# Packed inputs, new instruction orders, and the second attention's values as whole fp32 products

## The edit

The host lays out all inputs but gamma and beta in one flat array, block by block, so that each load is one contiguous stretch per partition, and joins Wk0 and the zero-padded context into one block `head`; x comes as two halves, gamma and beta as one array. The order of the loads is new: x before Wv0. The values of the second attention are computed by `whole` from the raw context and weights; the rounding of ctx and Wv to high parts on ScalarE and the subtractions for the low parts on GpSimd are gone, with their tiles. Attend is cut into its tail products and its main products, which stand apart in the order. The root of the layer norm goes from GpSimd (power of -0.5) to ScalarE (Sqrt, with a small activation ahead of it) and VectorE (reciprocal). The orders of all four engines are new.

```diff
+BLOCKS = (("head", KD * D + KD * JZ), ("wq0", KD * D), ("x0", N), ("x1", N), ("wv0", KD * D), ("wk0", KD * HALF),
+          ("wq0_cols", KD * HALF), ("wk1", KD * HALF), ("wv0_cols", KD * HALF), ("wv1_cols", KD * HALF),
+          ("wq1_cols", KD * HALF), ("mask", J), ("wo0", PAIRS // 2 * D), ("wo1", PAIRS // 2 * D))
+WIDTH = dict(BLOCKS)
+FIRST_COL = {name: sum(w for _, w in BLOCKS[:at]) for at, (name, _) in enumerate(BLOCKS)}
+ROWS_WIDTH = sum(WIDTH.values())
...
     "tensor": """
-        warm, keys0, values0_main, mix, values0_tail, scores0 0, scores0 1, scores0 2, scores0 3, keys 0,
-        turn0 0, turn0 1, turn0 2, turn0 3, keys 1, keys 2, y 0, y 1, values_tail, keys 3, queries 0,
-        queries 1, scores 0 0, queries 2, scores 0 1, keep, scores 1 0, queries 3, scores 1 1, scores 2 0,
...
+        warm, keys0, mix, scores0 0, scores0 1, scores0 2, values0_main, scores0 3, turn0 0, turn0 1,
+        values0_tail, turn0 2, turn0 3, keys 0, y 0, y 1, keys 1, keys 2, keys 3, queries 0, queries 1,
+        values_tail, scores 0 0, scores 0 1, queries 2, queries 3, scores 1 0, scores 1 1, values 0,
+        scores 2 0, scores 2 1, values 1, scores 3 0, scores 3 1, turn 0, keep, scores 4 0, turn 1,
...
     "scalar": """
-        keys0_out, ctx_hi, wq_hi 0, values0_hi, exp0 0, exp0 1, exp0 2, exp0 3, keys_hi 0, wv_hi 0, turn0_hi,
-        keys_hi 1, keys_hi 2, wv_hi 1, wv_hi 2, y_hi 0, y_hi 1, wo_hi 0, wq_hi 1, wo_hi 1, keys_hi 3,
-        queries_hi 0, wq_hi 2, queries_hi 1, values_tail_hi, wv_hi 3, exp 0 0, queries_hi 2, exp 0 1,
-        exp 1 0, queries_hi 3, wq_hi 3, exp 1 1, exp 2 0, values_out 0, exp 2 1, values_out 1, turned_out 0,
...
+        keys0_out, exp0 0, exp0 1, exp0 2, exp0 3, values0_hi, turn0_hi, keys_hi 0, wq_hi 0, y_hi 0,
+        wq_hi 1, y_hi 1, keys_hi 1, keys_hi 2, keys_hi 3, queries_hi 0, wq_hi 2, queries_hi 1, wo_hi 0,
+        values_tail_hi, exp 0 0, exp 0 1, values_tail_twice, exp 1 0, exp 1 1, queries_hi 2, values_out 0,
+        exp 2 0, exp 2 1, values_out 1, queries_hi 3, exp 3 0, exp 3 1, wq_hi 3, turned_out 1, exp 4 0,
...
+        turned_out 12, exp 14 1, attend_hi 4, attend_hi 5, exp 15 0, tail_half_hi 0, exp 15 1,
+        turned_out 14, attend_half_hi 6 0, attend_half_hi 7 0, tail_half_hi 1, turned_out 15, root_table,
+        attend_half_hi 6 1, attend_half_hi 7 1, deviation 0, deviation 1""",
...
     "gpsimd": """
-        wv_lo 0, wq_lo 0, ctx_lo, wv_lo 1, wv_lo 2, wq_lo 1, wv_lo 3, norm 0, wq_lo 2, norm 1, norm 2,
-        norm 3, wo_lo 0, norm 4, norm 5, wq_lo 3, norm 6, norm 7, wo_lo 1, norm 8, norm 9, wo_lo 2, norm 10,
-        norm 11, norm 12, norm 13, wo_lo 3, norm 14, norm 15, rstd 0, rstd 1""",
+        wq_lo 0, wq_lo 1, norm 0, norm 1, wo_lo 0, wq_lo 2, norm 2, wq_lo 3, norm 3, norm 4, norm 5,
+        norm 6, norm 7, wo_lo 1, wo_lo 2, norm 8, norm 9, norm 10, norm 11, wo_lo 3, norm 12, norm 13,
+        norm 14, norm 15""",
 }
 ORDERS = {engine: [(item.split()[0], *map(int, item.split()[1:])) for item in items.split(",")]
           for engine, items in ORDERS.items()}
...
-        if kind in ("queries", "attend", "attend_half"):
-            users[f"job{jobs % 2}"].append((kind, *at))
+        if kind in ("queries", "attend_tail", "attend_half_tail"):
+            users[f"job{jobs % 2}"].append((kind.removesuffix("_tail"), *at))
             jobs += 1
...
         @block.sync
         def _(sp):
-            def by_rows(w):
-                return w.rearrange("(k p) n -> p k n", p=P)
-
-            sp.dma_start(wk0_s[:, :, :], by_rows(wk0)).then_inc(wk0_in, 16)
-            sp.wait_ge(ctx_blank, 1)
-            sp.dma_start(ctx[:, :, 0:J], by_rows(ctxT)).then_inc(ctx_in, 16)
-            sp.dma_start(wq0_s[:, :, :], by_rows(wq0T)).then_inc(wq0_in, 16)
-            sp.dma_start(wv0_s[:, :, :], by_rows(wv0)).then_inc(wv0_in, 16)
-            sp.dma_start(x_cols[:, :, :], xT_v).then_inc(xT_in, 16)
-
-            def half_in(dst, w, n, into):
-                cols = slice(n * HALF, (n + 1) * HALF)
-                sp.dma_start(dst[:, :, cols], by_rows(w)[:, :, cols]).then_inc(into[n], 16)
-
-            half_in(wk_s, wk, 0, wk_in)
-            half_in(wq_raw, wq, 0, wq_in)
-            half_in(wk_s, wk, 1, wk_in)
+            def block_in(dst, name, into):
+                w = WIDTH[name]
+                rows = packed[P * FIRST_COL[name]:P * (FIRST_COL[name] + w)].rearrange("(p w) -> p w", w=w)
+                sp.dma_start(dst, rows).then_inc(into, 16)
+
+            def flat(tile):
+                return tile.rearrange("p a b -> p (a b)")
+
+            block_in(head[:, :], "head", head_in)
+            block_in(flat(wq0_s[:, :, :]), "wq0", wq0_in)
+            for half in range(2):
+                block_in(flat(x_halves[:, half, :, :]), f"x{half}", xT_in[half])
+            block_in(flat(wv0_s[:, :, :]), "wv0", wv0_in)
+            block_in(flat(wk_s[0]), "wk0", wk_in[0])
+            block_in(flat(wq_raw[0][:, :, :]), "wq0_cols", wq_in[0])
+            block_in(flat(wk_s[1]), "wk1", wk_in[1])
+            block_in(flat(wv_s[0]), "wv0_cols", wv_in[0])
+            block_in(flat(wv_s[1]), "wv1_cols", wv_in[1])
+            block_in(flat(wq_raw[1][:, :, :]), "wq1_cols", wq_in[1])
+            block_in(mask[:, :], "mask", mask_in)
             for n in range(2):
-                half_in(wv_s, wv, n, wv_in)
-            half_in(wq_raw, wq, 1, wq_in)
-            sp.dma_start(mask[:, :], causal).then_inc(mask_in, 16)
-            for n in range(2):
-                rows = slice(n * PAIRS // 2, (n + 1) * PAIRS // 2)
-                sp.dma_start(wo_raw[:, rows, :], by_rows(wo)[:, rows, :]).then_inc(wo_in[n], 16)
-            sp.dma_start(gamma_b[:, :], gamma.partition_broadcast(P)).then_inc(affine_in, 16)
-            sp.dma_start(beta_b[:, :], beta.partition_broadcast(P)).then_inc(affine_in, 16)
+                block_in(flat(wo_raw[:, n * PAIRS // 2:(n + 1) * PAIRS // 2, :]), f"wo{n}", wo_in[n])
+            sp.dma_start(flat(affine_b[:, :, :]), affine.partition_broadcast(P)).then_inc(affine_in, 16)
             for t in range(NT):
 
                 sp.wait_ge(result_ready, t + 1)
...
             def split_wq(c):
                 pool.wait_ge(wq_hi, c + 1)
-                cols = slice(c * D, (c + 1) * D)
-                lo(wq_s[1][:, :, cols], wq_raw[:, :, cols], wq_s[0][:, :, cols]).then_inc(wq_lo, 1)
-
-            def split_ctx():
-                pool.wait_ge(ctx_hi, 1)
-                lo(ctx_s[1][:, :, :], ctx[:, :, 0:JM], ctx_s[0][:, :, :]).then_inc(ctx_lo, 1)
-
-            def split_wv(c):
-                pool.wait_ge(wv_hi, c + 1)
-                cols = slice(c * D, (c + 1) * D)
-                lo(wv_parts[1][:, :, cols], wv_s[:, :, cols], wv_parts[0][:, :, cols]).then_inc(wv_lo, 1)
+                cols, part = slice(c * D, (c + 1) * D), slice(c % 2 * D, (c % 2 + 1) * D)
+                lo(wq_s[1][:, :, cols], wq_raw[c // 2][:, :, part], wq_s[0][:, :, cols]).then_inc(wq_lo, 1)
 
...
-            def inverse_deviation(half):
-
-                two = slice(2 * half, 2 * half + 2)
-                pool.wait_ge(moments_ready, 2 * (half + 1))
-                pool.tensor_scalar(var_eps[:, two], mean_var[:, two, 1], EPS, None, ALU.add).then_inc(var_ready, 1)
-                pool.wait_ge(var_ready, half + 1)
-                pool.tensor_tensor(rstd[:, two], var_eps[:, two], minus_half[:, :], ALU.pow).then_inc(rstd_ready, 1)
...
-            def split_wv(c):
-                act.wait_ge(wv_in[c // 2], 16)
-                cols = slice(c * D, (c + 1) * D)
-                copy(wv_parts[0][:, :, cols], wv_s[:, :, cols]).then_inc(wv_hi, 1)
...
+            def root_table():
+
+                act.activation(deviation[:, 0:1], eps[:, :], ACT.Sqrt).then_inc(rooted, 1)
+
+            def deviations(half):
+
+                two = slice(2 * half, 2 * half + 2)
+                act.wait_ge(moments_ready, 2 * (half + 1))
+                if half == 0:
+                    act.wait_ge(rooted, 1)
+                act.activation(deviation[:, two], mean_var[:, two, 1], ACT.Sqrt, bias=eps[:, :])\
+                    .then_inc(deviation_ready, 1)
+
...
+            def inverse_deviation(half):
+
+                two = slice(2 * half, 2 * half + 2)
+                dve.wait_ge(deviation_ready, half + 1)
+                dve.reciprocal(rstd[:, two], deviation[:, two]).then_inc(rstd_ready, 1)
 
...
             def keys_first():
-                pe.wait_ge(wk0_in, 16)
-                pe.wait_ge(ctx_in, 16)
+                pe.wait_ge(head_in, 16)
                 for m in range(KD):
...
             def values(h):
-                pe.wait_ge(ctx_lo, 1)
-                pe.wait_ge(wv_lo, 2 * (h + 1))
+                pe.wait_ge(wv_in[h], 16)
                 free_bank("values", h)
-                product(bank_of("values", h)[:, :], [tuple(c[:, k, :] for c in ctx_s) for k in range(KD)],
```

(122 more changed lines are left out.)

108 lines of the change are left out of this document (45 added, 63 removed).

## The computation

```python
def _L0_xattn_ref(left, right, Wq, Wk, Wv):
    ...
    q = jnp.einsum('bip,pd->bid', left, Wq)
    k = jnp.einsum('bjp,pd->bjd', right, Wk)
    v = jnp.einsum('bjp,pd->bjd', right, Wv)
    d = q.shape[-1]
    scores = jnp.einsum('bip,bjp->bij', q, k) * d ** (-0.5)
    attn = jax.nn.softmax(scores, axis=-1)
    out = jnp.einsum('bis,bsj->bij', attn, v)
    return out + left

def _L1_xattn_ref(Q, K, V, W_Q, W_K, W_V, W_O, ln_gamma, ln_beta):
    ...
    Qh = (Q @ W_Q).reshape(B, Lq, H, D_K).transpose(0, 2, 1, 3)
    Kh = (K @ W_K).reshape(B, Lk, H, D_K).transpose(0, 2, 1, 3)
    Vh = (V @ W_V).reshape(B, Lk, H, D_V).transpose(0, 2, 1, 3)
    scores = jnp.einsum('bhqd,bhkd->bhqk', Qh, Kh) / jnp.sqrt(jnp.float32(D_K))
    mask = jnp.triu(jnp.full((Lq, Lk), NEG_INF, jnp.float32), k=1)
    scores = scores + mask
    attn = jax.nn.softmax(scores, axis=-1)
    ctx = jnp.einsum('bhqk,bhkd->bhqd', attn, Vh)
    ctx = ctx.transpose(0, 2, 1, 3).reshape(B, Lq, H * D_V)
    out = ctx @ W_O
    x = Q + out
    mu = jnp.mean(x, axis=-1, keepdims=True)
    var = jnp.mean(jnp.square(x - mu), axis=-1, keepdims=True)
    return (x - mu) * jax.lax.rsqrt(var + LN_EPS) * ln_gamma + ln_beta
```

## The kernel as it stood

| what | value |
|---|---|
| time, median of three runs | 101.69 us (100.99 to 102.33) |
| time of the profiled execution | 101.14 us |
| its span, slowest core (the others 96.3 to 98.8) | 99.4 us |
| TensorE matmul busy | 86.2 us (87%) |
| ScalarE busy | 66.2 us (67%) |
| VectorE busy | 59.8 us (60%) |
| GpSimd busy | 48.1 us (48%) |
| granted TensorE clock, 8 to 17 us | 0.81 of full |
| TensorE busy, 42 to 60 us / 60 to 80 us | 17.36 of 18 / 20.00 of 20 |
| ScalarE busy, 17 to 25.4 us / 42 to 60 us | 7.92 of 8.4 / 16.37 of 18 |
| HBM read and written | 6.00 MB and 0.52 MB |
| chain of waits: TensorE / DMA / ScalarE / VectorE | 61% / 13% / 10% / 4% |

### One profiled run, no edit

One profiled execution on the slowest core, in us unless ns is written; L12 is line 12 of the kernel. 1 busy time (PEld: TensorE's weight loads), 2 busy tenths in 40 slices (PEclk: granted clock), 3 DMA queues, 4 the chain that ended last, 5 costly groups with the idle time before them and its releaser, 6 DMA issues.

```text
span 99.4 us, 1643 instructions; the slowest of 8 cores (96.3 to 99.4 us)
## 1 busy us (share of the span) xinstructions
PE 86.2 (87%) x526; PEld 67.7 (68%) x526; DVE 59.8 (60%) x143; ACT 66.2 (67%) x213; POOL 48.1 (48%) x62
## 2 busy tenths in 40 slices
PE   5972999498769999999989999999999999999800
PEld 5952959195547977878965589855999649795800
DVE  1000013698956869659794978766777718358581
ACT  5020004899796998989899989967999788371100
POOL 5999000066950145968613994684055582503030
PEclk9999589999999999999999999999999999999998
DMA  1989899995100000000000000000000000000113
GB/s 26 225 133 337 162 242 364 385 309 187 53 0 0 3 3 0 0 0 7 0 0 0 0 0 0 0 7 3 0 3 0 0 0 0 7 0 0 49 56 106
DMA packets 5064, 6.63 MB, mean 67 GB/s; under 512 B 320, under 2 KB 3264, under 8 KB 5056
## 3 DMA queue, kind: packets, MB, share of 16 engines
q1 hardware_dynamic: 5056, 6.53, 22.9%
HBM read 6.00 MB, written 0.52 MB: 66 GB/s over the span
## 4 chain that ended last, share of the span: by engine, by line
PE 61%; DMA 13%; ACT 10%; issue 5%; DVE 4%; SPq 3%; POOLq 1%; DVEq 0%; POOL 0%
PE scores L789 14%; DMA wq_raw<-wq_dram 13%; PE acc L789 12%; PE job L789 9%; PE turned_main L936 8%; PE job L966 6%; PE job L996 2%; PE job L947 2%; PE job L949 2%; ACT pt_tail L406 2%; DVE keys_lo L637 2%; PE turned_main L789 2%; ACT keys_hi L406 2%; ACT v_tail_hi L406 1%; ACT exps L503 1%
## 5 line engine op out<-in xcount | busy, mean ns | idle before, releaser
L354 POOL TENSOR_TENSOR probs<-exps,inv_sums 128x512 f32<-128x512 f32 (+1 forms) x32 | 21.7, 702 | 20.9 <-DVE inv_sums L670 20.8
L503 ACT ACTIVATE exps<-scores,neg_max 128x154 f32<-128x154 f32 x64 | 24.2, 390 | 2.9 <-DVE neg_max L664 1.7
L664 DVE TENSOR_REDUCE neg_max<-scores 128x2 f32<-128x308 f32 x32 | 15.1, 476 | 6.8 <-PE scores L789 6.2
L360 POOL TENSOR_TENSOR cT_lo<-pt_main,cT_hi 128x512 fp32r<-128x512 f32 x4 | 5.1, 1277 | 16.6 <-ACT cT_hi L406 16.6
L503 ACT ACTIVATION_READ_ACCUMULATOR exps<-scores,neg_max 128x1 f32 x64 | 13.0, 204 | 0.0
L789 PE MATMUL scores<-keys_hi,qT_hi 128*128 128x308 f32 x32 | 11.6, 363 | 0.8 <-ACT exps L503 0.6
L789 PEld LDWEIGHTS scores<-keys_hi,qT_hi 128*128 128x128 f32 x32 | 6.1, 190 | 6.1 <-issue 3.4
L936 PE MATMUL turned_main<-ident,probs 128*128 128x128 f32 x64 | 9.8, 276 | 0.2 <-ACT pt_main L406 0.2
L789 PE MATMUL scores<-keys_lo,qT_hi 128*128 128x308 f32 x32 | 9.7, 304 | 0.0
L789 PE MATMUL scores<-keys_hi,qT_lo 128*128 128x308 f32 x32 | 9.7, 303 | 0.0
L936 PEld LDWEIGHTS turned_main<-ident,probs 128*128 128x128 f32 x64 | 7.4, 140 | 2.8 <-issue 2.0
(11 more groups left out here) (136 smaller groups left out, 214.2 us busy)
## 6 DMA issues: line engine op xcount, KB each, us to landing
pt_main<-wk_dram SPq DMA_DIRECT2D x2, 512.0 KB, 11.0
wq_raw<-wq_dram SPq DMA_DIRECT2D x2, 512.0 KB, 13.4
pt_main<-wv_dram SPq DMA_DIRECT2D x2, 512.0 KB, 12.4
wo_raw<-wo_dram SPq DMA_DIRECT2D x2, 512.0 KB, 13.5
x_cols<-xT_dram SPq DMA_DIRECT2D x1, 512.0 KB, 7.9
out_dram<-yT SPq DMA_DIRECT2D x4, 128.0 KB, 1.8
wk_s<-wk_dram SPq DMA_DIRECT2D x1, 256.0 KB, 3.2
wq_s<-wq0T_dram SPq DMA_DIRECT2D x1, 256.0 KB, 6.9
```

What stands on the lines that cost most here:

```text
L354: last = pool.tensor_tensor(dst, exps[:, s % RING, :, first:first + width], inv_sums[:, t, :].unsqueeze(2).broadcast_to([P, HG, width]), A ...
L360: return pool.tensor_tensor(dst, whole, hi.bitcast(F32), ALU.subtract)
L503: last = act.activation(exps[:, s % RING, h, :], bank_of("scores", s, pair)[:, a * J:(a + 1) * J], ACT.Exp, bias=neg_max[:, t, h:h + 1], a ...
L664: dve.tensor_reduce(neg_max[:, t, 2 * pair:2 * pair + 2], two, AX.X, ALU.max, negate=True)\
```

## Timing with the edit

The kernel now needs 9.3% less time.

The changed kernel took 94.41 us as the median of four executions (92.36, 92.44, 96.38 and 96.70), beside 102.01 us for the kernel before on the same occasion. The two executions at 92.4 us over the four of before give a ratio of 0.907 (95% interval 0.895 to 0.919).

The account below looks back on a forecast made before the run. ScalarE was taken to bound the kernel from the first softmax to the steady part, TensorE the steady 55 us. Sum: 101.7 - 7 (earlier softmax) - 2 (roundings) + 1 (whole values) = 93.7, put at 94.0 us, range 91.0 to 97.5.

Parts of the forecast that it names:

- the earlier softmax: Opening: exponentials ahead of any rounding, mix ahead of the values; first exponentials near 10.5 instead of 17.44 us, about 7 us gained.
- Mix (Wq times keys0) ahead of the first values: TensorE's opening: mix no longer behind the first values, starting near 7.5 instead of 10.65 us.
- Larger pieces should land the first weights by about 6 to 7 us: Opening loads: larger pieces per descriptor land the first weights by about 6 to 7 us, mix's own having landed by about 9.
- the 2.26 us of mix: Opening on TensorE: mix takes between 1.21 us, as the same eight-instruction product later, and 2.26 us.
- The prediction's way to the other side: Opening: 6 MB come no faster, keys and queries wait for Wk and Wq, values cost 1 us more: 102.7 us.
- ScalarE is the chain, four roundings leave it: 2 us more: Between opening and steady part: four Wv roundings at 0.63 us leave ScalarE, two others come in or go out: 2 us gained.
- less 1 us for whole values: Whole fp32 values on TensorE: 1.75 to 2.0 us a half against 1.39 split, 1 us lost in all.
- The steady 55 us stay bound by TensorE with the same products: Steady part behind the opening and the ScalarE stretch: 55 us stay bound by TensorE, no gain in the sum.
- The layer norm's new root: Layer norm: the new root was counted at nothing in the sum.

## Review

### Why the prediction was right, and which of its steps missed

The prediction was 94.0 us, with 91.0 to 97.5 as its range, and faster by over 2% with a chance of 0.93. The kernel took 94.41 us. The direction is right and so is the largest step, the earlier softmax. Three other steps are not as told, and that the number came out within 0.5 us is partly luck: without a late core (one that ends some 4 us behind the others) the kernel took 92.4 us, a gain of 9.3 us where the sum had 8, and late cores in two of four executions, which the sum didn't have, put 2.0 us back onto the median. Where no other core is named, the times are those of core 4, the slowest before.

**The main cause: the first softmax starts 7 us earlier.** Before, ScalarE's fixed list held the exponentials behind the rounding of Wq, which idled 8.78 us until its load landed, and the exponentials began at 17.34 us; after, they begin at 10.34. The prediction had 17.44 to about 10.5. With the rounding alone put ahead of the exponentials again, the kernel took 96.95 us against 92.4 with no core late: 4.5 of the 9.3 us between 101.7 and 92.4. Of it 2.5 us are the later softmax itself. The rest is TensorE's rate, lost in two ways: five of the eight cores show a lower clock after the wait that the later softmax makes (core 4: 2.93 us without work, then 0.67 granted from 16 to 20 us), and two others, the slowest among them, ran their first products at half rate like the late core below.

**Mix (Wq times keys0) ahead of the first values, right in kind.** With the first values alone put back around mix, and their weights Wv0 loaded ahead of x, the kernel took 93.60 us, 1.2 us more. In the kernel before, the same order stood beside 2.63 us of waiting for Wv0 and a mix of 2.26 us instead of 1.29; what it cost there no run took apart.

**"Larger pieces should land the first weights by about 6 to 7 us": they land sooner still, but buy something else.** Mix's weights land at about 5.2 us (issued at 1.2, 4.0 us to landing). But with all loads unpacked and the new orders kept, three of eight cores were as fast as with packed loads, and five lost 3 to 4.5 us because TensorE ran at about half rate: mix took up to 2.42 us instead of 1.29. Three of them did so from their first product on, two after waiting 1.56 and 1.75 us for mix's weights. The kernel took 96.7 us so, and 93.5 us when only three more products of zeros kept TensorE busy until the first load was there. Without those zeros packing is worth 4.3 us against the changed kernel with no core late (2.3 us median against median), with them 0.6 us (93.5 against 92.9). The step that failed is the reading of the 2.26 us of mix: it stood in the sum as a slow or fast size of the product, not as a state of the engine that comes with idle time and lasts. In the kernel before, that state is in the record: behind the 2.63 us of waiting the granted clock (third from the right) was 0.50 over the whole of mix.

```profile
10.00:13.00 3.00, 3.00 (x14) 2.52 (x15) 0.05 (x1) 0.00 (x0) 0.00 (x0) 0.50 0.92 154
```

The prediction's way to the other side, that the later loads come no faster and hold up keys and queries, didn't come about even with the loads unpacked: on a core with its full rate (core 1) 17.0 us lie between the two softmaxes, as with packed loads, and ScalarE waits for no load between them.

**"ScalarE is the chain, four roundings leave it: 2 us more", less 1 us for whole values: right as a net, both terms too large.** The forecast took out four of ScalarE's roundings, of the second attention's value weights, between the first softmax and the second, and added the time of the values as whole fp32 products on TensorE. Between the two softmaxes the trace gives 0.13 us (7.13 against 7.00), since TensorE took over the chain: the first values, the last two tiles of scores and the first keys, which before were done while the softmax waited, now lie in this stretch, and TensorE is busy for 16.07 of its 16.99 us where it was for 13.82 of 17.12. Its whole values take 3.44 us where the split took 3.02 (1.63 for one half and 1.39 for the other, where the forecast took 1.39 for both), so they cost 0.4 and not 1 us. With the values split again the kernel took 93.59 us, so the exchange is worth 1.2 us net; the forecast's net was 1.

**"The steady 55 us stay bound by TensorE with the same products": missed.** From the second attention's first exponential to TensorE's last product core 4 took 57.9 us after and 59.7 before, 1.8 us less. Windows over that stretch (length, then TensorE's busy time, weight loads, VectorE, ScalarE, GpSimd, granted clock, DMA share, GB/s), before and then after:

```profile
34.46:94.14 59.68, 58.73 (x375) 45.66 (x372) 42.07 (x98) 47.97 (x171) 31.34 (x41) 1.00 0.01 2
```

```profile
27.33:85.22 57.89, 57.53 (x376) 46.44 (x374) 45.20 (x105) 47.48 (x171) 29.04 (x38) 1.00 0.01 4
```

TensorE's idle time in it fell from 0.95 to 0.36 us. The rest lies in busy time, though the stretch after holds four more products of the queries (34 against 30). A part that the traces can name is attend: its products over the 128 main context rows, 40 in both, are busy for 9.08 us before and 8.20 after. The new orders group them; that this is why they got shorter is not shown, as no run changed it alone, and where the remainder comes from stays open. The layer norm's new root, counted at nothing, is about that: from the last product to the end of the span both kernels took 5.3 us.

**Why 94.4 and not 92.4.** In two of four executions one core ended 4 us late. Its timeline (core 1 of the profiled execution) shows why:

```profile
5.18 2.42 PE L790 MATMUL job<-head 128*128 128x154 f32 x8 [0.77 <-DMA head<-packed_dram]
8.21 2.39 PE L790 MATMUL job<-keys,wq_s 128*128 128x154 f32 x8 [0.61 <-ACT keys L384]
11.18 2.42 PE L790 MATMUL scores<-mix,x_halves 128*128 128x154 f32 x8 [0.57 <-DVE mix L574]
```

Its first load landed 0.8 us later than core 4's, TensorE stood idle for 0.77 us between the warming products and keys0, and everything up to about 15 us ran at half rate. With ten instead of seven warming products all four executions took 92.7 to 93.3 us. That alone could be chance, as late cores are in 3 of 12 executions when the changed kernel and its two variants with the first values put back and with the values split again are taken together. With the loads unpacked, where the same three products took the late cores from six of six executions to none of four, it hardly could.

### What to carry to other kernels

Where each engine has a fixed list, look for an item that waits for a late load and needn't be done yet: everything behind it waits too, whatever its own inputs do. When the slow opening of one core differs from another by a whole factor in the same product, read the durations core by core before crediting a load: a fraction of a microsecond of idle TensorE can cost several, and a few dummy products that reach to the first load's landing did more here than faster loads, at a price of 0.5 us. When work is taken off an engine on the chain, count only as far as the next engine is behind it: here 1.2 of 2.9 us.

### What the runs showed of the hardware that wasn't expected

TensorE's rate in the opening went with how its first idle time fell. With seven warming products, which end at 4.4 us, cores that began keys0 at 4.9 us came out either way (the same mix took 1.29 us on one, 2.39 on the next), and the four cores of the changed kernel and its variants that began at 5.16 to 5.49 us kept half rate through keys0 and mix; on the late core above it lasted until about 15 us. It isn't the idle time alone, though: a core of the kernel before began keys0 only at 5.97 us and did it at full rate, in 1.28 us. And one core with ten warming products waited 1.77 us for mix's weights and still did mix in 1.32 us.

The granted clock shows only some of this. Where a core had its full rate and lost it in a wait, the clock reads 0.50: with the loads unpacked two cores did keys0 in 1.31 us, waited 1.56 and 1.75 us for mix's weights, and read 0.50 from 8 to 14 us with mix at 2.42 and 2.09. On a core that never reached its full rate it doesn't. By windows (columns as above) on the late core of the changed kernel, it reads 1.00 while mix takes 2.39 us:

```profile
5.18:10.00 4.82, 4.21 (x15) 3.86 (x16) 0.00 (x0) 0.43 (x1) 4.76 (x6) 1.00 1.03 289
10.00:15.00 5.00, 4.43 (x17) 3.96 (x16) 1.45 (x6) 0.96 (x4) 0.00 (x0) 1.00 0.91 311
```

That core, the last to end, also had the highest mean granted clock of the eight, 0.998. The duration of a product whose shape occurs elsewhere is the better witness. The Trainium skill, "TensorE: Matmul & The Clock Gate", section "What's actually happening", says that the throttled rate is the default and that activity releases it, with 1.2 GHz idle and 2.4 GHz busy. The ratio of the two durations of mix, 2.39 to 1.29 or 1.85, is near the 2 between these levels, and the cure by more warming products fits it too. The same page of the Trainium skill warns, under "Seeing it yourself", that the recorded clock events have been seen to be unreliable. The 1.00 above agrees with this warning.
